# Source one-hots on GpSimd, and cell blocks stored in making order and copied home later

**Trace summary.** One profiled execution on the slowest core, in us unless ns is written; L12 is line 12 of the kernel. 1 busy time (PEld: TensorE's weight loads), 2 busy tenths in 40 slices (PEclk: granted clock), 3 DMA queues, 4 the chain that ended last, 5 costly groups with the idle time before them and its releaser, 6 DMA issues. The chain is left out here.

```text
span 5257.1 us, 79533 instructions
## 1 busy us (share of the span) xinstructions
PE 3681.3 (70%) x22692; PEld 2854.5 (54%) x22694; DVE 2398.2 (46%) x7724; ACT 1353.4 (26%) x3470; POOL 1730.1 (33%) x1822
## 2 busy tenths in 40 slices
PE   4410166665399998544466658879899877977998
PEld 2310044442288864322345547749788756856877
DVE  6930155555521120899445541244322354554672
ACT  0000255450022223344333323315322200000122
POOL 4777676661677730000477740000000000001010
PEclk6555577776589999555677768859899988988999
DMA  2000233331100013122333320017300023323310
GB/s 98 19 3 3 54 100 97 97 97 24 37 4 3 3 58 147 40 54 55 85 105 105 105 57 12 2 48 223 90 0 0 2 88 105 128 93 109 126 42 24
DMA packets 283683, 334.69 MB, mean 64 GB/s; under 512 B 221632, under 2 KB 231830, under 8 KB 281936
## 3 DMA queue, kind: packets, MB, share of 16 engines
q1 hardware_dynamic: 213840, 212.31, 12.9%
q0 software_dynamic: 69632, 119.86, 9.1%
HBM read 252.41 MB, written 79.59 MB: 63 GB/s over the span
## 5 line engine op out<-in xcount | busy, mean ns | idle before, releaser
L1027 POOL DMA_INDIRECT rows<-table,meta_src x440 | 416.2, 946 | 781.3 <-PEq L1096 647.6
L415 POOL DMA_INDIRECT slots_src<-meta_dst,row_src x440 | 431.5, 981 | 261.2 <-issue 133.8
L2175 PEld LDWEIGHTS ph<-yT,w 128*128 128x128 f32 x4048 | 488.4, 193 | 41.2 <-issue 32.1
L2175 PE MATMUL ph<-yT,w 128*128 (+1 forms) x4048 | 503.7, 278 | 7.4 <-ACTq L2206 4.4
L1027 POOL DMA_INDIRECT rows<-table,meta_dst x440 | 416.2, 946 | 190.7 <-issue 100.8
L2222 ACT ACTIVATE h<-ph,b 128x128 f32<-128x128 f32 x1000 | 285.9, 368 | 704.1 <-PE pm L2180 610.6
L415 POOL DMA_INDIRECT slots_dst<-pay,row_dst x416 | 402.3, 967 | 186.4 <-issue 126.5
L2253 DVE TENSOR_TENSOR hm<-h,pm 128x512 f32<-128x512 f32 x200 | 137.4, 687 | 632.8 <-ACT h L2222 632.8
L1090 PE MATMUL pacc<-rows,oh 128*128 128x256 f32 x880 | 303.9, 499 | 174.0 <-DMA rows<-table,meta_src 155.0
L1560 PE MATMUL po<-parts,block 128*128 128x256 f16 (+1 forms) x3750 | 418.6, 273 | 1.1 <-DVEq L1639 1.1
L2195 PE MATMUL po<-w,hm 128*128 128x256 f32 x1600 | 398.8, 392 | 0.6 <-DVE hm L2253 0.6
(11 more groups left out here) (430 smaller groups left out, 5846.8 us busy)
## 6 DMA issues: line engine op xcount, KB each, us to landing
block<-cells_src SPq DMA_DIRECT2D x75, 800.0 KB, 4.4
block<-cells_dst SPq DMA_DIRECT2D x50, 800.0 KB, 4.3
table<-row SPq DMA_DIRECT2D x25, 896.0 KB, 3.6
cells_src<-stage SPq DMA_DIRECT2D x652, 32.0 KB, 1.5
cells_dst<-turned SPq DMA_DIRECT2D x25, 800.0 KB, 5.4
w<-in_f_w SPq DMA_DIRECT2D x4, 2048.0 KB
rows<-table,meta_dst POOLq DMA_INDIRECT x440
slots_src<-meta_dst,row_src POOLq DMA_INDIRECT x440, 2.1
```

Of the source, the lines that this page charges most:

```text
L415: pool.indirect_dma_start(out=S.slots, out_offset=bass.IndirectOffsetOnAxis(ap=S.row[:, c:c + 1], axis=0), in_=pay[:, c, :], in_offset=Non ...
L1027: pool.indirect_dma_start(out=rows[:, slot, :], out_offset=None, in_=table, in_offset=bass.IndirectOffsetOnAxis(ap=idx[:, n, field:field + ...
L2175: mm = pe.matmul(ph[g % 2][:, j, :], w1[:, c, n * P:(n + 1) * P], k.yT[:, c, ds(t * P, P)], start=(c == 0), stop=(c == KC - 1))
```

**Old kernel.**

| | before |
|---|---|
| time, median of 3 | 5257.61 us (5257.57 to 5259.25) |
| profiled execution: time, span | 5258.89 us, 5257.1 us |
| granted TensorE clock, mean | 0.775 |
| busy: PE, DVE, ACT, POOL | 3681.3, 2398.2, 1353.4, 1730.1 us |
| `dhot` and `shot` one-hots | 1,072 each, first at 2129.1 us |
| stores of blocks | 652 of 32 KB, 2135.6 to 2539.0 us |
| first and last gather of the typed stage | 2542.9 and 3091.9 us |

**Task.**

```
def _L2_gnn_ref(x, edge_index, W, b):
    h = jnp.einsum('nd,od->no', x, W) + b
    row, col = (edge_index[0], edge_index[1])
    msgs = h[col]
    out = jax.ops.segment_sum(msgs, row, num_segments=h.shape[0])
    return out
...
def _hconv(x, W, b, src, dst, n):
...
    m = jax.ops.segment_sum(xt[src], dst, num_segments=n) * Binv[:, None]
    out = jax.ops.segment_sum(m[dst], src, num_segments=n) * Dinv[:, None]
    return out + b
```

**Modification.** VectorE makes only `dhot`; GpSimd makes `shot`, with a semaphore of its own. Four blocks that were finished together are stored with one DMA into a new DRAM tensor, `segments`, in the order in which they are made. During the typed stage the sync engine, which had nothing to do there, copies each of the 652 blocks from `segments` to its home in `cells_src`, DRAM to DRAM, and the stage ends when all have landed.

```
--- before.py
+++ after.py
@@ -1029,7 +1029,7 @@
             in_offset=bass.IndirectOffsetOnAxis(ap=idx[:, n, field:field + 1], axis=0)).then_inc(got[slot // half], 16)
 
 
-def typed_aggregate(k, meta, btile, table, inv, acc):
+def typed_aggregate(k, meta, btile, table, inv, acc, beside):
 
 
 
@@ -1186,7 +1186,7 @@
             with dve.Fori(0, STEPS - 1) as i:
                 body(i, False)
             body(STEPS - 1, True)
-        run(k, {"gpsimd": gpsimd, "tensor": tensor, "scalar": scalar, "vector": vector})
+        run(k, {"gpsimd": gpsimd, "tensor": tensor, "scalar": scalar, "vector": vector}, beside)
 
 
 class Cells:
@@ -1448,7 +1448,7 @@
     noneb = sb("noneb", [P, 512], BF16)
     stage = sb("stage", [P, STAGES, 512], F16)
     pc = ps("pcells", [P, 4 * BANKS, P])
-    blank, hot, done, free = (k.sem(f"cells_{n}") for n in ("blank", "hot", "done", "free"))
+    blank, hot, located, done, free = (k.sem(f"cells_{n}") for n in ("blank", "hot", "located", "done", "free"))
     stored = [k.dma_sem(f"cells_stored{i}") for i in range(STAGES)]
 
     def vector(dve):
@@ -1459,9 +1459,16 @@
         for lot in range(LOTS):
             wait(dve, done, LOT * lot + LOT - RING)
             for n in range(lot * LOT, (lot + 1) * LOT):
-                dve.tensor_scalar(dhot[:, n % RING, :], iob[:], keys[:, n:n + 1], None, ALU.is_equal)
-                mm = dve.tensor_scalar(shot[:, n % RING, :], iob[:], locals_[:, n:n + 1], None, ALU.is_equal)
+                mm = dve.tensor_scalar(dhot[:, n % RING, :], iob[:], keys[:, n:n + 1], None, ALU.is_equal)
             mm.then_inc(hot, 1)
+
+    def gpsimd(pool):
+        pool.wait_ge(blank, 1)
+        for lot in range(LOTS):
+            wait(pool, done, LOT * lot + LOT - RING)
+            for n in range(lot * LOT, (lot + 1) * LOT):
+                mm = pool.tensor_scalar(shot[:, n % RING, :], iob[:], locals_[:, n:n + 1], None, ALU.is_equal)
+            mm.then_inc(located, 1)
 
     def tensor(pe):
         pe.wait_ge(blank, 1)
@@ -1472,6 +1479,7 @@
                 needs = awaited(k, mybir.EngineType.PE, T.need[0:1, lot:min(lot + LOT, LOTS), 0], 0, BLOCKS // 4)
             at = loaded(k, mybir.EngineType.PE, T.place[0:1, lot, :], 0, 4 * BANKS - 1)
             pe.wait_ge(hot, lot + 1)
+            pe.wait_ge(located, lot + 1)
             pe.wait_ge(free, needs[lot % LOT])
             for j in range(LOT):
                 n = lot * LOT + j
@@ -1487,7 +1495,7 @@
                 m = min(10, GROUPS - g)
                 ends = awaited(k, mybir.EngineType.Activation, T.ends[0:1, 4 * g + 3:4 * (g + m - 1) + 4:4], 0, STEPL)
             act.wait_ge(done, ends[g % 10])
-            wait(act, stored[g % STAGES], g // STAGES * 64)
+            wait(act, stored[g % STAGES], g // STAGES * 16)
             act.activation(stage[:, g % STAGES, :], pc[:, 4 * b:4 * b + 4, :].rearrange("p a b -> p (a b)"), ACT.Copy)
             act.drain()
             act.activation(pc[:, 4 * b:4 * b + 4, :].rearrange("p a b -> p (a b)"), none[:], ACT.Copy)
@@ -1495,16 +1503,28 @@
 
     def sync(sp):
         for g in range(GROUPS):
-            if g % 2 == 0:
-                m = min(2, GROUPS - g)
-                home = loaded(k, mybir.EngineType.SP, T.home[0:1, 4 * g:4 * (g + m)], 0, BLOCKS - 1)
             sp.wait_ge(free, BANKS + g + 1)
-            for j in range(4):
-                sp.dma_start(cells[:, ds(home[g % 2 * 4 + j], 1), :],
-                             stage[:, g % STAGES, j * P:(j + 1) * P].unsqueeze(1)).then_inc(stored[g % STAGES], 16)
+            sp.dma_start(cells[:, 4 * g:4 * g + 4, :],
+                         stage[:, g % STAGES, :].rearrange("p (j q) -> p j q", j=4)).then_inc(stored[g % STAGES], 16)
         for i in range(STAGES):
-            sp.wait_ge(stored[i], 64 * len(range(i, GROUPS, STAGES)))
-    return {"vector": vector, "tensor": tensor, "scalar": scalar, "sync": sync}
+            sp.wait_ge(stored[i], 16 * len(range(i, GROUPS, STAGES)))
+    return {"vector": vector, "tensor": tensor, "scalar": scalar, "sync": sync, "gpsimd": gpsimd}
+
+
+def bring_home(k, T, segments, cells):
+
+
+    SETS = 4
+    moved = [k.dma_sem(f"cells_moved{i}") for i in range(SETS)]
+
+    def sync(sp):
+        for s in range(0, BLOCKS, LOT):
+            home = loaded(k, mybir.EngineType.SP, T.home[0:1, s:min(s + LOT, BLOCKS)], 0, BLOCKS - 1)
+            for j in range(len(home)):
+                sp.dma_start(cells[:, ds(home[j], 1), :], segments[:, s + j:s + j + 1, :]).then_inc(moved[(s + j) % SETS], 16)
+        for i in range(SETS):
+            sp.wait_ge(moved[i], 16 * len(range(i, BLOCKS, SETS)))
+    return {"sync": sync}
 
 
 def dense_aggregate(k, ctx, cells, side, T, parts, acc, finish, flipped=None, tail=None, counted=True):
@@ -2434,6 +2454,7 @@
         inv = gsb("inv", [P, NT, NTYPE])
 
         by_src_cells, by_dst_cells = k.dram("cells_src", [P, BLOCKS, P], F16), k.dram("cells_dst", [P, BLOCKS, P], F16)
+        segments = k.dram("segments", [P, BLOCKS, P], F16)
         with ExitStack() as part, Span(k) as span:
             psb, _ = tensors(nc, part)
             raw = psb("raw", [P, 4, EC], I32)
@@ -2488,11 +2509,14 @@
             with ExitStack() as c:
                 span.phase(spread_edges(k, c, meta_s, by_src, T, keys, locals_))
             with ExitStack() as c:
-                span.phase(count_cells(k, c, T, keys, locals_, by_src_cells))
+                counting = count_cells(k, c, T, keys, locals_, segments)
+                span.pool(counting)
+                span.phase(counting)
         with ExitStack() as part:
             psb, _ = tensors(nc, part)
             acc = psb("acc", [P, NT, TW])
-            typed_aggregate(k, meta_s, bt_s, table7.rearrange("n (t d) -> (n t) d", t=NTYPE), inv, acc)
+            typed_aggregate(k, meta_s, bt_s, table7.rearrange("n (t d) -> (n t) d", t=NTYPE), inv, acc,
+                            bring_home(k, T, segments, by_src_cells))
             run(k, add_sums(k, acc))
         graph.close()
         with ExitStack() as part:
```

**Estimate beforehand.** GpSimd was to bound counting: 1,072 one-hots at 320 ns, 343 us plus a 12 us tail, 355 against 412 us, 57 saved. 5257.6 - 57 + 5 gave about 5206 us, range 5120 to 5320.

**Outcome.** The edit cost 4.7% of the run time.

The kernel takes 5505.26 us (median of 4, 5503.58 to 5506.82) against 5258.34 us before: 1.0469 of its time, interval 1.0451 to 1.0488. It is slower by 247 us.

A forecast was written before the change was run, and what follows sets the result against it.

The forecast's parts named there:

- VectorE is the limit of the counting stage and GpSimd becomes it: Counting stage: VectorE's 2,144 one-hots fill 350 of the first 375 us; afterwards GpSimd limits with 1,072 one-hots, 343 us.
- A copy of 128 elements would take 256 ns on GpSimd: GpSimd's base price in counting, by the slope from a 256-element copy (401 ns) and a fill of one (about 110 ns).
- With the scalar operand and the comparison, 320 ns: Estimated GpSimd time per source one-hot in counting, above the 256 ns plain copy; no row had its tensor_scalar.
- The strongest way to slower, 480 ns a step and 5378 us: Counting: engines hinder each other at SBUF, or GpSimd alone needs 480 ns; 515 + 12 us; slower had chance 0.22.
- The store waits go and the tail shrinks from 37 to about 12 us: End of counting: one store per group instead of four should remove ScalarE's 64 us of store waits; tail some 12 us.
- The copies home fit beside the gathers, 5 us: Typed stage: 652 copies, about 215 us of DMA, fit beside gathers at 37% DMA busy; 5 us added for last gathers.

**Why the prediction was wrong.**

The prediction forecast 5206 us, faster, with a range up to 5320 us. The kernel takes 5505.26 us. The main cause is the duration of one instruction: GpSimd's tensor_scalar that compares 128 bf16 numbers with a scalar per partition takes 593 ns, and 1,072 of them back to back are 635.9 us, where VectorE had made both one-hots of every step in 375 us. With that instruction back on VectorE and all else kept the kernel takes 5210.34 us, so it costs 295 us beside the new stores. With the old stores it costs 255 us (5508.7 against 5253.79 us, one run each).

- *VectorE is the limit of the counting stage and GpSimd becomes it.* Right. VectorE was busy for 350 of 375 us before, GpSimd for 635.92 of 636.20 us after.
- *A copy of 128 elements would take 256 ns on GpSimd.* Not too low: with copies in the place of the comparisons GpSimd took 238 ns each. That is no price of the copy alone, since VectorE's one-hots ran in step with the copies and were slowed by them; a copy by itself may be quicker, and then it is luck that the two numbers lie so close.
- *With the scalar operand and the comparison, 320 ns.* This is the step that failed. It added 64 ns without a row for them; the comparison took 593 ns, 355 more than the measured copy. A constant in place of the scalar per partition brings the 593 ns to 510, so tensor_scalar itself is most of it; whether by its comparison or by other work of it, no run tells. At half the columns it took 438 ns. The prediction's own sum with 593 ns in place of 320 comes to 5257.6 + (636 + 12 - 412) + 5 = 5499 us, 6 us from the measured time: the rest of the sum stood. Small misses in it cancel in part: the tail was 4.5 us longer than forecast, the gathers cost nothing where 5 us were allowed, and the work ahead grew by 5.7 us.
- *The strongest way to slower, 480 ns a step and 5378 us.* It had the sign and not the size, and its first reason was not what happened. With VectorE idle GpSimd still needs 581 ns, and the kernel took 5487.66 us. Nor did the two engines take turns, 163 + 320 ns. The contention that it named is there, and small for GpSimd: its compares start 577 ns apart where VectorE does nothing and up to 688 ns apart where it works. VectorE's one-hots within a lot, 163 ns apart before, are 185 ns apart on average beside the comparisons (its busy time over count, 199 ns, also holds the last one's full duration in each lot of eight), and 236 ns apart beside copies. The Trainium skill says in GPSIMD Engine Reference, Key points, that GpSimd shares its SBUF interfaces with VectorE and contends with VectorE's two-port modes; the traces show such a slowing of both engines, though no run tells in which mode VectorE was.
- *The store waits go and the tail shrinks from 37 to about 12 us.* Right in kind. With the one-hots on VectorE and grouped stores the time from first one-hot to first gather fell from 413.8 to 365.3 us: VectorE's 25 us of waits went and the tail became 16.7 us. That gain of 48 us was there only while VectorE set the pace. Under GpSimd's limit putting the old stores back, straight to the blocks' homes, made that stretch only 8.7 us longer (661.4 against 652.7 us) and the kernel about 3 us slower.
- *The copies home fit beside the gathers, 5 us.* They cost nothing that shows: first to last gather took 549.0 us before and 548.9 us after, and 549.9 us with GpSimd's one-hots but without the copies. The shares of the DMA queues in the 577 us of the stage, one line from before and two from after (q0 carries the gathers, q1 the copies; packets, MB, share of the DMA engines' time):

```profile
q0 software_dynamic: 21120, 57.70, 37.2%
q0 software_dynamic: 21120, 57.70, 37.4%
q1 hardware_dynamic: 93888, 21.41, 16.9%
```

The gathers took 37.2% before and 37.4% with the copies beside them. The copies took 16.9%, 0.169 x 577 x 16 / 83,456 = 18.7 ns per piece of 256 B, 97.5 us of DMA time in all, less than half of the 215 us that the prediction allowed. The sync engine had started the last copy 53 us before the last gather.
- *The work ahead of the stage.* The prediction had nothing for it; it became 5.7 us longer (see the last section).

**What to carry to other kernels.**

Before work moves to another engine, the receiving engine's time for that very operation, type and width has to be known; a neighbouring row (a copy for a comparison) was wrong here by a factor of 2.5, and the count of 1,072 turned that into 295 us. Where no row has it, the range must reach as far as the unknown price times the count does: here each 100 ns were 107 us, as long as GpSimd set the pace. An instruction's time in one run can also hold the other engine's hindrance, so a price to be carried over is measured with the neighbour idle. And a change of two parts may hide a gain in a loss: deferring the scatter of the blocks to a stage in which the sync engine was idle gained 0.9% together with storing four blocks at a time (5258.52 to 5210.34 us); no run parts those two.

**What the runs showed of the hardware.**

GpSimd's time for an instruction of 128 bf16 numbers per partition, busy time over 1,072, in the same place of the same stage, beside VectorE's one-hots where nothing else is said:

| GpSimd instruction | ns each |
|---|---|
| copy (in step with VectorE; alone not measured) | 238 |
| compare with a constant (535 from start to start) | 510 |
| compare with a scalar per partition | 593 |
| the same, VectorE idle | 581 |
| the same, 64 columns | 438 |
| (VectorE: the same compare, 128 columns, GpSimd idle) | 163 |

The comparison of one input with a scalar is 3.6 times slower than on VectorE. The Trainium skill says in GPSIMD Engine Reference, Engine selection, that GpSimd is about twice slower for elementwise operations of two inputs and roughly at line rate with one; for this operation of one input and a scalar the measurement differs and decides.

Scatters and gathers of GpSimd that lie ahead of the counting stage, and that the change doesn't touch, became 7 to 9 ns longer each. First the kernel before, then the kernel after, then the one with copies in place of the comparisons (min/median/max ns, first and last start):

```profile
L415 POOL DMA_INDIRECT slots_src<-meta_dst,row_src x440: 954/958/2493, 1330.1 to 1894.4; - x147
L415 POOL DMA_INDIRECT slots_dst<-pay,row_dst x416: 954/958/2540, 67.0 to 594.9; - x139
```

```profile
L415 POOL DMA_INDIRECT slots_src<-meta_dst,row_src x440: 963/967/2495, 1336.4 to 1904.7; - x147
L415 POOL DMA_INDIRECT slots_dst<-pay,row_dst x416: 963/967/2389, 67.6 to 599.1; - x139
```

```profile
L415 POOL DMA_INDIRECT slots_src<-meta_dst,row_src x440: 954/958/2492, 1327.8 to 1892.1; - x147
L415 POOL DMA_INDIRECT slots_dst<-pay,row_dst x416: 954/958/2547, 67.2 to 594.8; - x139
```

The three kernels without a tensor_scalar on GpSimd show 958 ns, the five with one 967 or 971 ns. The 440 gathers between the two groups of scatters went from 946 to 953 ns. The last scatter starts 10.3 us later than before and the first one-hot 5.7 us, so the slower scatters and gathers account for the 5.7 us, as far as the traces tell. The gathers behind the counting stage take 946 ns as before; in the two kernels that show 971 ns they take 949, and their median compare is 603 ns long and not 596, so a difference of 1% between GpSimd's times in two kernels is no sign of their edit. Why a later instruction of another kind should lengthen earlier ones was not tested and stays open.
